# Pattern attention over a group-normalised image: output stores moved from the loads' queue to ScalarE's queue

## The edit

The 400 stores are issued from ScalarE's program. The store of a chunk stands in the loop over steps, right after the evacuation of x, seven steps after the chunk's last step, and still waits for GpSimd's add. SyncE's loop no longer issues stores: for each chunk it waits for that chunk's store, refills its buffer, and then issues the load for the statistics. There are 20 semaphores for stores in place of 2.

```diff
--- before.py
+++ after.py
@@ -31,6 +31,8 @@
 TURN_LAG = 3
 MIX_LAG = 4
 RECIP_LAG = 3
+STORE_LAG = 7
+STORES = HELD + XBUFS
 
 STATS_STEPS = 134
 SUM_AT, MEAN_AT, SQUARES_AT, MOMENTS_AT, SCALE_AT = 137, 139, 142, 144, 147
@@ -120,7 +122,7 @@
         added = sem("added")
 
         x_loaded = [sem(f"x_loaded{i}") for i in range(XBUFS)]
-        out_stored = [sem(f"out_stored{i}") for i in range(2)]
+        out_stored = [sem(f"out_stored{i}") for i in range(STORES)]
         slab_loaded = [sem(f"slab_loaded{i}") for i in range(SLAB_BUFS)]
 
         pair_used = sem("pair_used")
@@ -170,7 +172,7 @@
                 sp.dma_start(x_sb[:, i % XBUFS, :], x_chunks[b * CHUNKS + i]).then_inc(x_loaded[i % XBUFS], 16)
 
             def wait_stored(w):
-                sp.wait_ge(out_stored[w % 2], (w // 2 + 1) * 16)
+                sp.wait_ge(out_stored[w % STORES], (w // STORES + 1) * 16)
 
             for j in range(SLABS):
                 if j >= SLAB_BUFS and j % 2 == 0:
@@ -213,14 +215,9 @@
 
             for w in range(B * CHUNKS):
                 b, a = divmod(w, CHUNKS)
-                wait_group(sp, added, w * GROUP_CHUNK + GROUP_CHUNK - 1)
-                sp.dma_start(out_chunks[b * CHUNKS + input_chunk(a)],
-                             chunk_place(b, a)).then_inc(out_stored[w % 2], 16)
+                wait_stored(w)
+                refill(w)
                 load_ahead(b, a)
-                if w > 0:
-                    wait_stored(w - 1)
-                    refill(w - 1)
-            wait_stored(B * CHUNKS - 1)
 
         @block.gpsimd
         def _(pool):
@@ -291,9 +288,17 @@
                 act.activation(prob_sb[:, g % RING, :], turn_ps[:, g % BANKS, 0:TILES * P],
                                ACT.Exp).then_inc(probs, 1)
 
-            for s in range(G + MIX_LAG + 1):
+            def store(w):
+                b, a = divmod(w, CHUNKS)
+                wait_group(act, added, w * GROUP_CHUNK + GROUP_CHUNK - 1)
+                act.dma_start(out_chunks[b * CHUNKS + input_chunk(a)],
+                              chunk_place(b, a)).then_inc(out_stored[w % STORES], 16)
+
+            for s in range(G + STORE_LAG):
                 if s < G:
                     evacuate_x(s)
+                if s >= STORE_LAG and (s - STORE_LAG) % GROUP_CHUNK == GROUP_CHUNK - 1:
+                    store((s - STORE_LAG) // GROUP_CHUNK)
                 if 0 <= s - MIX_LAG - 1 < G:
                     scale(s - MIX_LAG - 1)
                 if 0 <= s - TURN_LAG < G:
```

## What the kernel has to compute

```python
# x: (8, 200, 288, 128) float32; pattern, Wq, Wk: (128, 128)
h = group_norm(x, groups=32)            # per image, over rows, columns and 4 channels
pat_k = pattern @ Wk.T + bk
qry = h @ Wq.T + bq
weight = softmax(qry @ pat_k.T / sqrt(128))
out = x + weight @ pattern
```

## Where the time went without the edit

| what | value |
|---|---|
| time, median of 3 runs | 2606.86 us (2602.36 to 3651.98) |
| the profiled execution | 2595.96 us, span 2594.3 us |
| PE busy | 2434.8 us (94%) |
| DVE busy | 2223.4 us (86%) |
| ACT busy | 2068.4 us (80%) |
| POOL busy | 1226.9 us (47%) |
| moved by DMA | 641.91 MB, mean 247 GB/s |

### Its profile

How to read it: one execution, slowest core, us unless ns; L and a number is a source line. 1 busy time by engine, 2 the same in 40 slices (tenths; PEclk the granted TensorE clock), 3 DMA queues, 4 the chain that set the end, 5 groups by cost and what they waited for, 6 DMA issues and landing times.

```text
span 2594.3 us, 72624 instructions
## 1 busy us (share of the span) xinstructions
PE 2434.8 (94%) x21672; PEld 2410.9 (93%) x21672; DVE 2223.4 (86%) x10958; ACT 2068.4 (80%) x6001; POOL 1226.9 (47%) x1241
## 2 busy tenths in 40 slices
PE   0499999999999999999999999999999999999998
PEld 0499999999999999999999999999999999999998
DVE  6898888988888888988889888898988988977776
ACT  0388888878888887888878888888888888888887
POOL 0144445544544445444455444544445544555454
PEclk9999999999999999999999999999999999999999
DMA  9767885777857887578875788668886687542554
GB/s 390 284 224 276 281 283 207 243 275 273 280 198 252 279 277 262 201 259 280 285 248 197 279 279 282 236 213 282 290 277 212 226 286 246 197 156 109 196 199 176
DMA packets 156622, 641.91 MB, mean 247 GB/s; under 512 B 17616, under 2 KB 18000, under 8 KB 156240
## 3 DMA queue, kind: packets, MB, share of 16 engines
q1 hardware_dynamic: 155520, 637.08, 70.2%
q10 hardware_dynamic: 720, 0.20, 0.0%
HBM read 401.28 MB, written 235.93 MB: 246 GB/s over the span
## 4 chain that ended last, share of the span: by engine, by line
PE 62%; DMA 20%; ACT 5%; POOL 5%; SPq 4%; DVE 2%; issue 2%; ACTq 0%; POOLq 0%; DVEq 0%
PE logit_ps L490 20%; PE mix_ps L505 20%; DMA x_sb<-in_x_dram 17%; PE xT_ps L473 11%; PE turn_ps L498 10%; POOL x_sb L264 4%; ACT y_sb L284 4%; SPq L163 3%; DMA slab<-in_x_dram 3%; ACT xT_sb L277 1%; DVE stats L322 1%; SPq L217 1%; DVE logit_ps L368 0%; DVE shift_sb L375 0%; POOL spread L239 0%
## 5 line engine op out<-in xcount | busy, mean ns | idle before, releaser
L264 POOL TENSOR_TENSOR x_sb<-x_sb,y_sb 128x384 f32<-128x384 f32 x840 | 841.8, 1003 | 878.2 <-ACT y_sb L284 877.5
L368 DVE CUSTOM_DVE_ANT_0 logit_ps<-logit_ps,bias_sb 128x128 f32<-128x128 f32 x3600 | 952.0, 320 | 280.5 <-PE logit_ps L490 266.7
L284 ACT ACTIVATE y_sb<-mix_ps,rsum 128x128 f32<-128x128 f32 x3600 | 1056.9, 366 | 50.4 <-DVE rsum L384 26.8
L490 PE MATMUL logit_ps<-M_sb,xT_sb 128*128 128x128 f32 x7200 | 1003.8, 276 | 8.2 <-DVE shift_sb L375 8.2
L505 PE MATMUL mix_ps<-pat_aug,prob_sb 128*128 128x129 f32 x7200 | 1001.8, 275 | 2.7 <-ACT prob_sb L291 2.7
L277 ACT ACTIVATE xT_sb<-xT_ps 128x384 f32<-128x384 f32 x1200 | 588.7, 491 | 465.2 <-PE xT_ps L473 449.6
L490 PEld LDWEIGHTS logit_ps<-M_sb,xT_sb 128*128 128x128 f32 x7200 | 899.8, 192 | 10.5 <-DVE shift_sb L375 10.1
L505 PEld LDWEIGHTS mix_ps<-pat_aug,prob_sb 128*128 128x128 f32 x7200 | 898.7, 192 | 4.8 <-ACT y_sb L284 4.0
L322 DVE BATCH_NORM_STATS2 stats<-slab 128x6 f32<-128x360 f32 x1280 | 659.0, 525 | 22.2 <-DMA slab<-in_x_dram 22.2
L375 DVE TENSOR_TENSOR shift_sb<-logit_ps,top 128x384 f32<-128x384 f32 x1200 | 653.0, 544 | 28.3 <-DVE top L368 0.9
L291 ACT ACTIVATE prob_sb<-turn_ps 128x384 f32<-128x384 f32 x1200 | 601.1, 501 | 2.0 <-PE turn_ps L498 1.2
(11 more groups left out here) (43 smaller groups left out, 72.2 us busy)
## 6 DMA issues: line engine op xcount, KB each, us to landing
slab<-in_x_dram SPq DMA_DIRECT2D x400, 576.0 KB, 5.4
x_sb<-in_x_dram SPq DMA_DIRECT2D x280, 576.0 KB, 5.9
out_dram<-x_sb SPq DMA_DIRECT2D x280, 576.0 KB, 3.2
out_dram<-slab SPq DMA_DIRECT2D x120, 576.0 KB, 3.2
Wk_sb<-in_L_conv_Wk_dram ACTq DMA_DIRECT2D x1, 64.0 KB, 4.6
pat_aug<-in_L_conv_pattern_dram ACTq DMA_DIRECT2D x1, 64.0 KB, 5.7
Wq_sb<-in_L_conv_Wq_dram ACTq DMA_DIRECT2D x1, 64.0 KB, 6.9
bq_sb<-in_L_conv_bq_dram ACTq DMA_DIRECT2D x1, 0.5 KB, 9.0
```

Source lines behind the costliest of these rows:

```text
L264: pool.tensor_tensor(group_columns(g), group_columns(g), y_sb[:, g % RING, :], ALU.add).then_inc(added, 1)
L284: last = act.activation(tile(y_sb, g % RING, t), tile(mix_ps, g % BANKS, t, C, W1), ACT.Copy, scale=rsum[:, g % RING, t:t + 1])
L368: last = dve.tensor_tensor_reduce(own, own, bias_sb[:, :], 1.0, LOWEST, ALU.add, ALU.max, top[:, g % RING, t:t + 1])
L490: last = pe.matmul(tile(logit_ps, g % BANKS, t), tile(xT_sb, g % RING, t), M_sb[:, b % 2, :], start=True, stop=True)
```

## Timing with the edit

Change in run time: -1.5%.

The changed kernel took 2565.44 us (median of 4 runs) against 2604.61 us before: a ratio of 0.9851, 95% interval 0.9809 to 0.9893. One of the four runs behind the 2604.61 took 3651.98 us, in a slower state of the chip, and is left out of the ratio. The change saves 39 us, about half of the gain forecast.

What follows compares the result with a forecast made beforehand. The prediction took TensorE's waits for x from the ring as the loss to be won, at most 88 us. 2607 - 88 + 10 for ScalarE's issuing and leftover stalls gave about 2530 us, between 2508 and 2595.

Steps and rivals of the forecast that it cites:

- Faster by over 2%: Outcome for the whole kernel's time, given a chance of 0.62, against 0.32 for within 2% and 0.06 for slower.
- The cause of the gain: In the ring of x chunks, the refill stands behind a store and a statistics load, 2.3 us then 5.78 us of load.
- The ceiling: TensorE's ring steps: 840 of 1200 steps, each about 0.105 us slower than in held slabs, so 88 us at most.
- takes 3.2 us to land: After the change a store leaves ScalarE about 2 us after the add and lands in 3.2 us; the refill follows.
- earlier start of 2.7 us: Ring refill starts about 5.5 us after the add instead of 8.2, room for a 0.9 us stall in three chunks.
- The rival in the prediction: Stores and loads on two queues slow each other, the 2.7 us are spent, time near 2600 us; within 2%: chance 0.32.
- The refill's landing: A ring refill no longer queues behind a store, so it should land sooner than the median 5.9 us.
- The cost on ScalarE: 0.34 us for each of 400 stores, 136 us, falls into 465 us idle; 10 us charged with leftover stalls.

## Afterwards

### Why the prediction was half right

The prediction said that the ring of x buffers cost at most 88 us, that the refill stood behind a store and a statistics load, that the change would start it 2.7 us earlier, and that nearly all of the 88 us would go: 2530 us. The kernel took 2565.44 us (ratio 0.9851), inside the range up to 2595, with 39 of the 77 us. Faster by over 2%, the outcome that it held likeliest, did not come; the forecast also started from 2607 us, where later runs of the kernel before had medians of 2595 and 2596, against which the gain is 30 or 31 us.

**The cause of the gain: right, and shown.** With only the order of the two loads swapped and every store left in SyncE's queue, the kernel took 2521.31 us against 2596.34 (ratio 0.9716). The refill no longer waits behind 576 KB that nobody needs soon. With only the stores moved, and the loads in their old order, it took 2700.25 us (ratio 1.0404). So the new order is the main cause of the gain, and the moved stores, as placed, give part of it back: of the 75 us that the order wins alone, the change keeps 39 at most.

**The ceiling: close, and somewhat too high.** 88 us were read from the pace, 2.09 us a step in the ring against 1.99 in the slabs, and charged to the ring of all eight images. The last image has no statistics loads beside it, and in the kernel before its ring already ran at 1.99 us a step (busy us and instructions of PE first, then its weight loads, DVE, ACT and POOL):
```profile
2440.00:2520.00 80.00, 80.00 (x724) 80.00 (x723) 60.17 (x321) 65.99 (x202) 40.09 (x40) 1.00 0.60 202
```
Without its 105 steps the same sum gives 735 x 0.105 = 77 us. Two kernels that do all of the work nearly without stalls, one with only the two loads swapped and one with the store a step earlier, won 75 and 76 us, and one with small statistics loads 79 us.

**The step that failed: "takes 3.2 us to land".** The store's landing time was taken from the kernel before and mis-sized: it measured 4.5 us at the median, 7.55 us in one stall that was read, and 9.7 us at the most, where the kernel before had no store above 5.3 us. The 3.2 us belonged to an order in which the loads were issued right after a store and had 4 to 5 us before the next. The change starts each refill and statistics load only when a store has landed, which puts them beside the next store. Of the earlier start of 2.7 us that was forecast, 1.3 us go to the median store and all of it to those that take longest. (By its own terms the start should have been 3.1 us earlier: 6 + 2.3 is 8.3 us and not 8.2, and 2 + 3.2 is 5.2 and not 5.5; that does not change the outcome.) Two runs show that this lost room is what was missing: with the statistics loads cut to 64 KB stores took 3.4 us and the kernel 2516.93 us; with the store one step (2 us) earlier the kernel took 2520.77 us.

**The rival in the prediction: right in kind.** It said that stores and loads on two queues would slow each other until the 2.7 us were spent, near 2600 us. They were spent only in some chunks. Nor is having two queues the fault: with the same sequence of late store, wait, refill and statistics load in SyncE's queue alone a store took 6.8 us and the kernel 2981.09 us. What counted in these runs is which transfers were in flight or ahead in the queue when the store started.

**The refill's landing: right.** It was to land sooner than 5.9 us, and took 4.7 us.

**The cost on ScalarE: charged too high.** 0.34 us for each of 400 stores was entered as up to 10 us together with leftover stalls. That it falls into ScalarE's idle time was right. At a store of the changed kernel the issue (955.93 to 956.27) lies inside the evacuation (955.91 to 956.40). With the store one step earlier it did take ScalarE's time, and ScalarE's waits before the evacuation fell to 249.3 us, from 361.8 in the kernel of the same time whose stores SyncE issues (the two loads swapped, 2521.31 us); yet it took only 2520.77 us. The kernel with small statistics loads, which issues all 400 stores from ScalarE, lost nothing to it in the stretch read: TensorE was busy for 200.00 of 200 us.

Not settled: how much of the lengthened store comes from sharing the DMA engines and how much from sharing memory, since no run separates the two.

### What to carry to other kernels

In a ring of buffers, issue the transfer that somebody waits for ahead of the one that is only early; that swap alone was worth 2.8% here. Moving the stores to another queue added nothing to it at best: 2520.77 us with them on ScalarE's queue a step earlier, 2521.31 with them left on SyncE's. A landing time read from a profile belongs to what was in flight at that moment: before it is used in a sum, see which transfers the change will put beside it. A store that frees a buffer should leave as soon as its data is ready, as 2 us of lag decided here between 2565.44 and 2520.77 us.

### What the runs showed of the hardware

Whether the 0.34 us of a store's issue took time from ScalarE depended on when the add that it waits for was done. With the add over 1.6 us before, the issue ran while the engine was executing the evacuation in front of it. With the store one step earlier the add ended only 0.02 us before the evacuation did, and the issue stood behind the evacuation: ScalarE idled 0.45 us.

A second queue did more than save issue time. The Trainium skill, Trainium Kernel Development and Optimization, section Key Constraints, says that DMAs from several issuing engines run on the same 16 DMA engines and interleave, and that issuing from several "only saves the sequencer's issue time". The interleaving is borne out by the store of 7.55 us beside two loads. The second half isn't borne out for a program that waits on a store before it loads: with late stores, two queues took 2565.44 us and one queue 2981.09, because in one queue the store stood behind both loads (6.8 us instead of 4.5) and each turn of the loop waited for it. Where no load stood ahead of a late store, the second queue gave no time, as the Trainium skill has it: 2521.31 us with one queue and the loads swapped, 2520.77 with two and the store a step earlier.

Where TensorE waited most, its granted clock fell too: the mean over the execution was 0.965 in the kernel with late stores in one queue and 0.999 in the kernel before. Two windows of the former, around a long wait of TensorE (busy us and instructions of PE, its weight loads, DVE, ACT, POOL, then clock, DMA share, GB/s):
```profile
574.00:576.00 2.00, 0.00 (x0) 0.00 (x0) 0.00 (x0) 0.00 (x0) 0.00 (x0) 0.50 0.98 346
...
584.00:586.00 2.00, 2.00 (x11) 2.00 (x10) 2.00 (x11) 1.89 (x6) 1.32 (x2) 0.50 0.14 55
```
TensorE had been idle before the first, and the clock there is the lower of its two levels, 1.2 instead of 2.4 GHz. In the second it works again, still at the lower level, and runs 11 matmuls in 2 us where it ran 21 at the higher level just before the wait. PE's busy time grew from 2434.8 to 2520.0 us, so by this estimate the clock costs about 85 of that kernel's 386 us; its waits for the ring and for VectorE grew by 303 us.
